# Second bias on POOL, norm additions two tiles later, and the splat weights made in the opening

### What does this kernel compute?

```python
x = L0_attn_token_embeddings                      # (2, 1024, 128), float32
xn = _layernorm(x)
x = x + _L0_attn_ref(xn, ...) + _L0_ffn_ref(xn, ...)
xn = _layernorm(x)
x = x + _L1_attn_ref(xn, ...) + _L1_ffn_ref(xn, ...)

def _L0_attn_ref(x, ...):                         # "splat" attention, 64 splats
    d2 = jnp.maximum(x2 + p2[None, None, :] - 2.0 * xp, 0.0)
    gauss = splat_amplitudes * jnp.exp(-0.5 * d2 / (scales * scales))
    attn = jnp.einsum('bis,bjs->bij', gauss, gauss)
    attn = attn / (jnp.sum(attn, axis=-1, keepdims=True) + EPS)
    return jnp.einsum('btd,de->bte', jnp.einsum('bij,bjd->bid', attn, v), Wo)

def _L0_ffn_ref(x, ...):
    x = x + _msa(_layernorm(x, ln1_w, ln1_b), w_qkv, w_proj)     # 16 heads of 8, full softmax
    x = x + _moe_mlp(_layernorm(x, ln2_w, ln2_b), ...)           # best of 8 experts, 128 -> 512 -> 128
    return x

def _L1_attn_ref(x, ...):                         # 16 x 16 window of pairs of keys, 16 heads
    A = jnp.einsum('bshd,bsjhd,bskhd->bshjk', Q, K_win, Kp_win) / jnp.sqrt(jnp.float32(D))
    ...
    out = Z.reshape(b, s, OUT_DIM) @ Wo.T + x
    return (out - mu) / jnp.sqrt(var + LN_EPS) * gamma + beta

def _L1_ffn_ref(hidden_states, ...):              # best of 8 experts
    h = jax.nn.gelu(jnp.einsum('td,edf->etf', x, w1) + b1[:, None, :], approximate=False)
    y = jnp.einsum('etf,efd->etd', h, w2) + b2[:, None, :]
    return chosen expert's y * scores
```

### What was edited?

The bias of the second experts is no longer three bfloat16 rows that TensorE multiplies by ones: it is loaded on all partitions, and POOL copies the tile's expert row (`take_b2`) and adds it to the tile (`add_b2`) before it sends it. In the second experts the results of the early tiles are copied out by VectorE and not by ScalarE, the norm additions begin two tiles later, go one to a tile, and the last ones stand behind the last tile. The first norm's rows are made by ScalarE and not by POOL, and turning them, the squared distances and the Gauss weights move from the splat chain to the opening, between units 7 and 18; the scores now wait for these weights. The first 26 units use a ring of four banks. The parts are stored by head group, group 0 first and the others behind its loads, and the columns of the weights are ordered to suit. What is cut below is where buffers lie, and code that only moves.

```diff
...
 RAWS = 4
+V_BANK = (7, 7, 0, 1)
...
 PROJECT_FROM = 4
-NORM_TILES = (2, 1, 1) * 4
+NORM_TILES = (0, 0) + (1,) * 9 + (0, 0)
 EW = HID + FT * D
...
 SC, MX, MXN, YB = 0, 4, 3, 7
+LEAD_MX, LEAD_MXN, LEAD_R = 4, 4, 52
 MSA_BANK = (4, 5, 7, 1)
...
     return X * (2 * UNITS + 1) - (X > 0) + i + (X > 0 and i >= 2 * TURN_AT)
+def ring_bank(r):
+    return LEAD_MX + r % LEAD_MXN if r < LEAD_R else MX + r % MXN
+def ring_before(r):
+    return next((q for q in range(r - 1, -1, -1) if ring_bank(q) == ring_bank(r)), -1)
...
-        def store_parts(i):
+        def store_parts(i, g, s_name="parts_stored4"):
             w, c = QK_ITEMS[i]
-            to = (ks_d if w else qs_d)[c].rearrange("j d h t -> (d h) j t")
-            load(to, parts[:, w, :, c * CH:(c + 1) * CH], f"parts_stored{min(i, EARLY + 1)}")
+            to = (ks_d if w else qs_d)[c, g].rearrange("j d h t -> (d h) j t")
+            load(to, parts[g * HG * DK:(g + 1) * HG * DK, i], s_name)
...
             sp.wait_ge(sem("early_parts"), i + 1)
-            store_parts(i)
+            store_parts(i, 0, f"parts_stored{i}")
         sp.wait_ge(sem("parts_stored0"), 16)
...
         sp.wait_ge(sem("late_parts"), 1)
-        store_parts(3)
+        store_parts(EARLY, 0, "parts_stored3")
         sp.wait_ge(sem("parts_stored3"), 16)
...
         load_rest(0)
-        for G in range(1, RING):
+        for i in range(EARLY + 1):
+            for g in range(1, NG):
+                store_parts(i, g)
+        sp.wait_ge(sem("parts_stored4"), (EARLY + 1) * (NG - 1) * 16)
+        load_group(1)
+        sp.wait_ge(sem("maxrow_in"), 16)
+        for G in range(2, RING):
             load_group(G)
...
+            if tag == "m1":
+                pool.wait_ge(sem("b2_in"), 16)
+            def add_b2(n):
+                pool.wait_ge(sem("tile_ys_ready"), n + 1)
+                pool.wait_ge(sem("b2_taken"), n - FIRST_TILE[tag] + 1)
+                pool.tensor_tensor(ys[:, n % ER, :], ys[:, n % ER, :], b2_now[:, n % 2], ALU.add) \
+                    .then_inc(sem("b2_added"), 1)
+            def take_b2(n):
+                e = pool.value_load(tile_expert[0:1, n:n + 1], min_val=0, max_val=E - 1)
+                pool.tensor_copy(b2_now[:, n % 2], b2_rows[:, bass.ds(e * D, D)]).then_inc(sem("b2_taken"), 1)
             def send(turn, u):
-                pool.wait_ge(sem("tile_ys_ready"), turn * XR + (u + 1))
+                if tag == "m1":
+                    add_b2(turn * XR + u)
+                    if turn * XR + u + 1 < FIRST_TILE[tag] + MTILES:
+                        take_b2(turn * XR + u + 1)
+                    pool.wait_ge(sem("b2_added"), turn * XR + u - FIRST_TILE[tag] + 1)
+                else:
+                    pool.wait_ge(sem("tile_ys_ready"), turn * XR + (u + 1))
                 pool.indirect_dma_start(
...
+            if tag == "m1":
+                take_b2(FIRST_TILE[tag])
             for n in range(FIRST_TILE[tag], FIRST_TILE[tag] + MTILES):
...
                     .then_inc(sem("empty_ready"), 1)
-                pool.wait_ge(sem("ln_scale"), B)
-            if 2 <= X < 2 + B:
-                first_norm(X - 2)
-            if X == 2 + B:
-                split_b2()
             if X % QH == 1 and RING <= (X + 3) // QH < GROUPS:
...
         act.activation(wgs[:, 1:2], wgs[:, 0:1], ACT.Sqrt).then_inc(sem("wg_norm"), 1)
+        act.wait_ge(sem("splat_in"), 64)
+        act.activation(scol[:, 0:1], splat_ls[:], ACT.Exp).then_inc(sem("splat_scale"), 1)
         for i in range(1, LATE):
...
         take_v(3)
+        def first_norm(c):
+            for t in range(4 * c, 4 * c + 4):
+                b, j = divmod(t, MT)
+                last = act.activation(xn_tok[:, t, :], x_tok[:, t, :], ACT.Identity, scale=lnb[:, b, 6, j:j + 1],
+                                      bias=lnb[:, b, 2, j:j + 1])
+            last.then_inc(sem("xn_ready"), 1)
+        def take_xnT(c):
+            act.wait_ge(sem("xnT_in_psum"), c + 1)
+            if c >= 2:
+                act.wait_ge(sem("d2_in_psum"), c - 1)
+            act.activation(xn_turned[:, c % 2, 0], ps[:, 2 + c % 2, :], ACT.Copy)
+            act.activation(xn_turned[:, c % 2, 1], ps[:, 2 + c % 2, :], ACT.Square).then_inc(sem("xnT_ready"), 1)
+        def take_d2(c):
+            cs = slice(c * CH, (c + 1) * CH)
+            act.wait_ge(sem("d2_in_psum"), c + 1)
+            act.activation(gaussT[:, cs], ps[0:S, c % 2, :], ACT.Relu, bias=scol[:, 4:5]).then_inc(sem("gauss_steps"), 1)
+            act.wait_ge(sem("gauss_steps"), 2 * c + 1)
+            act.activation(gaussT[:, cs], gaussT[:, cs], ACT.Exp, scale=scol[:, 3:4]).then_inc(sem("gauss_steps"), 1)
+            act.wait_ge(sem("gauss_steps"), 2 * c + 2)
+            act.activation(gaussT[:, cs], gaussT[:, cs], ACT.Copy, scale=splat_amp[:]).then_inc(sem("gaussT_ready"), 1)
+        act.wait_ge(sem("splat_scale2"), 2)
+        for c in range(NCH):
+            first_norm(c)
+        act.wait_ge(sem("early_parts"), EARLY)
+        take_xnT(0)
+        take_xnT(1)
+        for i in range(EARLY):
+            act.wait_ge(sem(f"parts_stored{i}"), 16)
+        act.wait_ge(sem("parts_stored4"), (EARLY + 1) * (NG - 1) * 16)
+        take_d2(0)
+        take_xnT(2)
+        take_d2(1)
+        take_xnT(3)
+        take_d2(2)
+        take_d2(3)
...
             r = ring_place(X, 2 * u)
-            if r >= 2:
-                pe.wait_ge(sem("ring_taken"), r - 1)
+            if ring_before(r + 1) >= 0:
+                pe.wait_ge(sem("ring_taken"), max(ring_before(r), ring_before(r + 1)) + 1)
+            if ring_bank(r) == YB or ring_bank(r + 1) == YB:
+                pe.wait_ge(sem("v_taken"), QH)
+                pe.wait_ge(sem("gate1_w_steps"), 4)
             for half, (keys, at) in enumerate(((Ks, h * T), (Kh, h * CH))):
                 side = slice(half * HALF, half * HALF + MXK)
-                pe.matmul(ps[:, MX + (r + half) % MXN, :],
+                pe.matmul(ps[:, ring_bank(r + half), :],
                           Qs[side, slot, (qh * HG + h) * CH + q * P:(qh * HG + h) * CH + (q + 1) * P],
...
                 pe.wait_ge(sem("ksrows_one"), 16)
-                pe.wait_ge(sem("raw_taken"), LATE)
+                pe.wait_ge(sem("gaussT_ready"), NCH)
             if pair == 0 and m == 0:
...
                 pe.wait_ge(sem("v_taken"), NCH)
+                pe.wait_ge(sem("ring_taken"), max(r for r in range(LEAD_R) if ring_bank(r) == YB) + 1)
             for h in range(HG):
...
             mm.then_inc(sem("pv_done"), 1)
+        TURN_AFTER, D2_AFTER = (7, 8, 12, 15), (10, 13, 16, 18)
+        def turn_xn(c):
+            pe.wait_ge(sem("xn_ready"), c + 1)
+            pe.wait_ge(sem("raw_taken"), LATE)
+            if c >= 2:
+                pe.wait_ge(sem("xnT_ready"), c - 1)
+            for t in range(4 * c, 4 * c + 4):
+                m = pe.transpose(ps[:, 2 + c % 2, (t % 4) * P:(t % 4 + 1) * P], xn_tok[:, t, :], ident[:])
+            m.then_inc(sem("xnT_in_psum"), 1)
+        def distances(c):
+            pe.wait_ge(sem("xnT_ready"), c + 1)
+            if c < 2:
+                pe.wait_ge(sem("v_taken"), NCH)
+                pe.wait_ge(sem("splat_scale2"), 2)
+            else:
+                pe.wait_ge(sem("gaussT_ready"), c - 1)
+            pe.matmul(ps[0:S, c % 2, :], splatT[:], xn_turned[:, c % 2, 0], start=True, stop=False)
+            pe.matmul(ps[0:S, c % 2, :], ones[:, 0:S], xn_turned[:, c % 2, 1], start=False, stop=True) \
+                .then_inc(sem("d2_in_psum"), 1)
...
                 v_products(U - LATE + 5)
+            if U in TURN_AFTER:
+                turn_xn(TURN_AFTER.index(U))
+            if U in D2_AFTER:
+                distances(D2_AFTER.index(U))
         for n in range(HALVES * MT + 1):
...
                 expert_gelu(tag, turn * XR + u, u % ER, func, copies is not None)
-                if copying and turn * XR + u > n0:
-                    copies.results(turn, u - 1)
...
             if t % 4 == 0:
-                pe.wait_ge(sem("xn_ready"), t // 4 + 1)
-            m = pe.transpose(ps[:, t // 4, (t % 4) * P:(t % 4 + 1) * P], xn_tok[:, t, :], ident[:])
-            if t % 4 == 3:
-                m.then_inc(sem("xnT_in_psum"), 1)
-        route_counts("m0", 7)
-        pe.wait_ge(sem("splat_scale2"), 1)
-        for c in range(NCH):
-            cs = slice(c * CH, (c + 1) * CH)
-            pe.wait_ge(sem("xnT_ready"), c + 1)
-            pe.matmul(ps[0:S, c, :], splatT[:], xnT[:, cs], start=True, stop=False)
-            pe.matmul(ps[0:S, c, :], ones[:, 0:S], xsqT[:, cs], start=False, stop=True) \
-                .then_inc(sem("d2_in_psum"), 1)
-        for t in range(NT):
-            if t % 4 == 0:
                 pe.wait_ge(sem("gaussT_ready"), t // 4 + 1)
...
                     m = pe.matmul(ps[:, 4 + s, 0:D], hid[:, s, f, :], wcur[:, s, HID + f * D:HID + (f + 1) * D],
-                                  start=f == 0, stop=f == FT - 1 and tag == "m0")
```

(83 more changed lines are left out.)

61 lines of the change are left out of this document (25 added, 36 removed).

### What did one profiled run look like?

One profiled execution on the slowest core, in us unless ns is written; L12 is line 12 of the kernel. 1 busy time (PEld: TensorE's weight loads), 2 busy tenths in 40 slices (PEclk: granted clock), 3 DMA queues, 4 the chain that ended last, 5 costly groups with the idle time before them and its releaser, 6 DMA issues.

```text
span 1010.8 us, 21699 instructions
## 1 busy us (share of the span) xinstructions
PE 905.0 (90%) x8008; PEld 455.0 (45%) x8008; DVE 801.4 (79%) x1663; ACT 607.2 (60%) x926; POOL 446.5 (44%) x691
## 2 busy tenths in 40 slices
PE   3649999999999999987958899999999999997984
PEld 2202222222222222757955455555555555554974
DVE  6589999999999992544664798899999998986364
ACT  6206777777777778470326466566666666655832
POOL 3042124000000005042540389997878778785342
PEclk9559999999999999975988899999999999998998
DMA  4333712021221000501226111110000000001113
GB/s 124 104 98 77 153 49 65 9 72 30 43 60 27 1 1 1 168 29 51 66 82 201 38 33 36 37 31 23 28 23 28 26 25 29 23 18 33 41 38 102
DMA packets 70717, 53.59 MB, mean 53 GB/s; under 512 B 8628, under 2 KB 64932, under 8 KB 70613
## 3 DMA queue, kind: packets, MB, share of 16 engines
q1 hardware_dynamic: 67445, 46.73, 17.5%
q0 software_dynamic: 3168, 5.48, 1.8%
HBM read 38.21 MB, written 13.69 MB: 51 GB/s over the span
## 4 chain that ended last, share of the span: by engine, by line
PE 71%; DVE 10%; POOL 7%; ACT 5%; issue 4%; DMA 2%; SPq 1%; DVEq 0%; ACTq 0%; POOLq 0%
PE ps L1249 12%; PE ps L1233 11%; PE ps L1200 9%; PE ps L1568 8%; PE ps L1531 8%; PE ps L1401 4%; PE ps L1411 4%; PE ps L1544 3%; PE ps L1519 3%; DVE mx_halves L1742 3%; PE ps L1552 2%; POOL arena L783 1%; DVE z_and_den L2028 1%; POOL arena L765 1%; ACT arena L941 1%
## 5 line engine op out<-in xcount | busy, mean ns | idle before, releaser
L1742 DVE TENSOR_REDUCE mx_halves<-ps 128x1 f32<-128x512 f32 x512 | 329.6, 686 | 25.3 <-PE ps L1200 20.3
L941 ACT ACTIVATE arena<-ps 128x1024 f32<-128x1024 f32 x256 | 248.1, 1021 | 109.7 <-PE ps L1233 109.5
L1991 DVE TENSOR_REDUCE key_max<-ps 128x64 f32<-128x1024 f32 x128 | 156.5, 1223 | 26.6 <-PE ps L1531 20.7
L1249 PE MATMUL ps<-arena 128*32 128x512 f32 x1024 | 136.9, 607 | 0.6 <-ACT arena L941 0.6
L1074 ACT ACTIVATE arena<-ps 128x1024 f32<-128x1024 f32 x128 | 131.0, 1024 | 9.0 <-PE ps L1552 7.1
L1233 PE MATMUL ps<-arena 123*128 123x512 bf16 x512 | 135.6, 386 | 0.3
L1531 PE MATMUL ps<-arena 64*128 64x256 f32 x1024 | 132.0, 377 | 1.1 <-POOL arena L765 1.0
L1083 ACT ACTIVATE xnT_and_red<-ps 128x256 f32<-128x256 f32 x128 | 49.1, 383 | 129.8 <-DVE xnT_and_red L2020 127.2
L1200 PE MATMUL ps<-arena 48*128 48x512 bf16 x512 | 105.5, 409 | 24.0 <-DVE mx_halves L1742 21.0
L676 POOL CAST max_parts<-neg_max 128x16 bf16<-128x16 f32 x16 | 3.1, 194 | 253.8 <-DVE neg_max L1731 240.3
L1200 PEld LDWEIGHTS ps<-arena 48*128 48x128 bf16 x512 | 24.7, 93 | 180.6 <-DVE mx_halves L1742 168.4
(11 more groups left out here) (300 smaller groups left out, 1300.8 us busy)
## 6 DMA issues: line engine op xcount, KB each, us to landing
arena<-v_padded SPq DMA_DIRECT2D x128, 64.0 KB
arena<-in_L_ffn_w SPq DMA_DIRECT2D x2, 2048.0 KB, 9.7
arena<-in_L_ffn_w SPq DMA_DIRECT2D x16, 256.0 KB, 6.1
m_tokens_sorted<-xnT_and_red SPq DMA_DIRECT2D x2, 1548.0 KB, 15.2
arena<-m_tokens_sorted SPq DMA_DIRECT2D x48, 64.5 KB, 1.9
arena<-q_parts SPq DMA_DIRECT2D x32, 96.0 KB
arena<-q_parts SPq DMA_DIRECT2D x80, 32.0 KB
arena<-k_parts SPq DMA_DIRECT2D x24, 96.0 KB
```

Source lines behind the costliest of these rows:

```text
L941: act.activation(probs[:, k % 2, 2 * pair:2 * pair + 2, :], ps[:, 2 * pair:2 * pair + 2, :], ACT.Exp, scale=SCALE) \
L1249: mm = pe.matmul(ps[32 * h:32 * h + 32, YB, :], Vg[:, G % RING, m, h, :], probs[:, n % 2, h, :], start=m == 0, stop=m == MT - 1)
L1742: dve.tensor_reduce(mxh[:, X % 2, i % 2, i // 2:i // 2 + 1], ps[:, MX + r % MXN, :], AX, ALU.max, negate=True).then_inc(sem("ring_taken"), 1)
L1991: dve.tensor_reduce(cmax[:, n % 2].rearrange("p (g s) -> p g s", s=TB), ps[:, t:t + 2, :].rearrange("p a (g s j) -> p (a g) s j", s=TB, j= ...
```

### How long did it take before?

| stage of the profiled execution | span, us | PE busy | DVE busy | ACT busy | POOL busy | granted clock |
|---|---|---|---|---|---|---|
| opening, 0 to 50 | 50 | 26.86 | 27.95 | 24.44 | 9.23 | 0.78 |
| opening and first scores, 50 to 100 | 50 | 36.68 | 44.54 | 18.36 | 17.63 | 0.71 |
| attention, 150 to 200 | 50 | 49.27 | 48.39 | 37.34 | 12.42 | 1.00 |
| splat and scatter, 440 to 480 | 40 | 31.14 | 12.94 | 11.61 | 17.77 | 0.62 |
| second experts, 940 to 980 | 40 | 36.03 | 20.09 | 24.83 | 17.18 | 0.96 |
| end, 980 to 1011 | 31 | 17.03 | 16.95 | 7.99 | 8.71 | 0.84 |

### What was predicted before the run?

It took three places with separate limits: VectorE in the opening, the splat chain then scatter before first experts, VectorE's wait for POOL's power in second experts. Stated sum: 1011.5 + 3 - 4 - 4 - 2.5 + 1 = 1004.0 us, range 997.0 to 1010.5.

### What happened to the run time?

The kernel now needs 1.3% less time.

The changed kernel takes 999.0 us (median of 4 runs, 995.9 to 1002.3) against 1011.95 us for the kernel before beside it: ratio 0.987, 95% interval 0.9835 to 0.9905, so about 13 us less. Its runs scatter over 6 us, those of before over 3 us. The profiled execution took 998.48 us.

A forecast was written before the change was run, and what follows sets the result against it.

The forecast's parts named there:

- 3 us lost in the opening: Opening, units 7 to 18: sixteen transposes and eight float32 matmuls put between units lose 3 us, net of smaller first stores.
- 4 us gained by the splat weights: Between attention and first experts: weights made early start the splat chain some 12 us sooner; first tile near 463.6 us.
- 4 us by the norm additions: Second experts: VectorE's 3.29 us wait for POOL's power should be over two tiles later, about 4 us gained.
- 2.5 us by the bias: Second experts: bias matmul, 0.16 us for each of 24 tiles, leaves TensorE; with last norm additions moved, 2.5 us gained.
- 1 us lost at the end: End of second experts: the last tile's addition on POOL stands on the end, 1 us lost.
- the early part of the opening: Start of the opening: smaller first stores bring the first unit perhaps 1 us forward.
- the forecast took 4 us for it: Opening: a distance step of float32 matmuls between units could take TensorE about 4.1 us.
- the forecast's worst case: Opening: distance steps of 4.1 us outlast the four banks' 2.7 us of VectorE work; some 2 us lost four times.
- 0.6 us a tile: Second experts: POOL's addition and copy beside each send, estimated at 0.6 us a tile.

### Why was the prediction right in its range and wrong in two of its steps?

**The main causes of the measured outcome.** The change gains 13 us, 14.1 us between the two traces. One of the two largest gains lies in the second experts, where the norm additions begin two tiles later: put back to where they were, the kernel took 1005.4 us, 5.7 us more by the ratios, and that round of experts 70.4 us and not 65.4 us. The other is the fourth PSUM bank of the first ring, in the opening: with three banks the kernel took 1004.98 us, 5.6 us more. The fourth bank pays for the splat weights that are made there, and the first units and the products between them end 2.9 us earlier. Between scores and first experts the splat chain no longer holds the first tile: that stretch is 391.9 us on average over six traces without the work there, 395.9 us over two with it. The bias on POOL costs 3.6 us. These pieces act on one another and do not simply add up.

**The forecast.** It was 1004.0 us, range 997.0 to 1010.5 us; 999.0 us lies inside. Its terms (3 us lost in the opening, 4 us gained by the splat weights, 4 us by the norm additions, 2.5 us by the bias, 1 us lost at the end) add up to 1005.0 us and not to the 1004.0 us that it states, so they forecast 6.5 us of gain where 13 were measured. For the second experts they gave 5.5 us and the traces 5.2 us (6.0 us less to the last send, 0.8 us more behind it). That is luck, since one term there was too small and another had the wrong sign.

**The opening: forecast 3 us lost, measured 2.8 us won. This step failed.** It took VectorE for the limit, at 1.35 us for each unit's pair, and so gave the fourth bank no gain of its own, only a buffer for the inserted work. It also put the early part of the opening at 1 us. The table cuts the opening at the first unit behind the last float32 product that stands between the first units; every inserted transpose stands behind that point.

| kernel | wait for the first keys, us | first two products, us | unit behind the last product at | from there to the first scores |
|---|---|---|---|---|
| before | 3.0 | 2.07, 2.08 | 42.4 | 29.8 |
| before, ring of four banks | 3.2 | 2.08, 2.08 | 41.8 | 26.9 |
| changed | 2.2 | 1.65, 1.98 | 39.5 | 30.0 |
| changed, norm additions at once | 2.8 | 2.07, 2.08 | 41.9 | 29.9 |
| changed, bias on TensorE | 1.5 | 1.13, 1.12 | 37.2 | 33.0 |
| changed, ring of three banks | 2.0 | 1.43, 2.07 | 38.8 | 35.0 |
| changed, no splat weights | 1.1 | 1.12, 1.13 | 37.6 | 25.9 |
| changed, no splat weights, three banks | 1.8 | 1.12, 2.07 | 39.8 | 29.6 |

What limited the ring of three was the handoff. TensorE can refill only one bank while VectorE reads the pair, and each unit goes around a loop of a matmul, a semaphore and a reduction: units stood 1.39 us apart at half clock, 1.20 us at full clock (40.95 to 42.15 us in the kernel with three banks and no weights). With four banks they stood 1.20 us apart at half clock too. The last column, one execution a row, shows the fourth bank's worth: 2.9 us in the kernel before, 3.7 us in the changed one without the weights, 5.0 us in the changed one. It also shows that the inserted work was sized about right where the forecast took 4 us for it: it costs 4.1, 4.0 and 7.1 us with four banks, and 5.4 us with three. One pair of distance products (1.97 and 1.92 us) empties all four banks, as the forecast's worst case had said. So behind the cut the changed kernel stands where the kernel before stood, 30.0 against 29.8 us, and the 2.8 us are won ahead of it.

There the first unit comes 0.2 to 1.6 us earlier in the six traces with the new stores than in the two with the old ones, which fits the forecast's 1 us. What it left out is that the products behind a shorter wait run at a higher clock:

```profile
32.37 0.61 PE L1200 MATMUL ps<-arena 48*128 48x512 bf16 x2 [3.00 <-DMA arena<-k_parts]
32.91 2.07 PE L1151 MATMUL ps<-z_and_den,wqkv 128*128 128x512 f32 x2
```

These rows are the kernel before. The changed kernel without the weights waited 1.1 us and took 1.12 us for the same product, and over the eight rows of the table the two products together take longer the longer the wait was. The Trainium skill, page "TensorE: Matmul & The Clock Gate", section "HAM oscillation — how this bites in real kernels", tells of matmuls that run cold after a wait for data; these two traces agree with it, 2.07 us against 1.12 us for the same product. How much of this a single execution catches is partly chance: three kernels with the same stores, ring and weights reach the cut at 37.2, 39.5 and 41.9 us. Which of the stores, the order of loads or the small operations in front shortened the wait was not separated.

**Moving the splat weights: forecast 4 us gained, measured 4.0 us in that stretch. Right,** and for the reason given: in the kernel before the first tile waited for a copy of the splat result, and now it waits 11.9 us in TensorE's row for rows that POOL's sixteen sends release, which is the floor of this stage. No run made the move alone; the 4.0 us compare the kernels with the work there and those without. The price in the opening is 4.0 to 7.1 us, so the move paid for itself at best. The kernel without any of the weight work, which keeps the gain of the stretch and is spared the price, was by the middle 4.5 us faster than the changed one, but the intervals of the two overlap (0.9787 to 0.9865 and 0.9835 to 0.9905). Whether the weights were better left where they were, beside the new ring, stays open; that kernel was not run.

**The norm additions: forecast 4 us, measured 5.0 us. Right, a little small.** With additions at once the second experts took 70.4 us to the last send, against 65.4 us on average over four traces without. The table cuts this round at starts of tiles.

| kernel | first 12 tiles, us | next 2 | next 9 | last tile to last send |
|---|---|---|---|---|
| before | 32.1 | 10.1 | 21.7 | 6.6 |
| changed | 29.1 | 3.9 | 23.0 | 8.5 |
| changed, norm additions at once | 29.1 | 11.1 | 22.3 | 8.0 |
| changed, bias on TensorE | 31.0 | 4.4 | 19.9 | 6.5 |

The pause is the second column: VectorE stood 4.2 us before POOL's power of 3 us and TensorE 4.6 us before VectorE. The forecast left out what the pause does behind it: the next eight matmuls took 1.82 us in the kernel before, where such eight take 1.06 us later, and the granted clock over 930 to 980 us was 0.93 with the pause and 1.00 without. Later additions take 7.2 us out of these two tiles, and 1.2 us come back behind them, where POOL now lags.

**The bias on POOL: forecast 2.5 us gained and 1 us lost, measured 3.6 us lost. This step failed.** With the bias matmul back on TensorE the same stretch took 61.8 us, not 65.4 us, and the kernel 996.4 us. The early tiles did gain: 2.8 us each with a projection beside them, against 3.1 us with the bias matmul, 1.9 us over the first twelve. Then POOL's addition (0.52 us), copy (0.34 us), send (1.05 us) and the gaps between them filled a tile's time, so that POOL's idle time before VectorE's results fell from 30.8 to 5.9 us. Once the power has held it for 2.95 us, from 950.40 us, it never waits for a result again: its last 15 sends start every 2.1 us from 954.25 to 983.70 us, and they alone set when the last result leaves. From 925 to 986 us POOL's send, addition and copy are 41% of the chain that ended last, where in the kernel with the matmul TensorE's hidden and result products are 72% of it. The table shows what that costs against the matmul, 3.1 us in the nine tiles and 2.0 us at the end. POOL stood 2.7 us behind when the last tile was ready: VectorE's copy of it starts at 980.97 us and the send at 983.70 us, where in the kernel with the matmul the send starts 0.6 us after the copy does. VectorE's own additions, which read two SBUF inputs, rose from 352 to 443 ns, and some of its copies waited for a stored result, 1.7 to 7.3 us in all in the four kernels with the bias on POOL and late additions. The forecast had POOL's added work at 0.6 us a tile, where it measures 0.86 us, and charged it only at the end. The Trainium skill, page "SBUF — State Buffer", section "SBUF: two separate sides", says that VectorE operations with two SBUF inputs and GpSimd operations that read SBUF exclude each other on a shared port pair; the trace agrees with it, 443 against 352 ns.

**The bias and the norm additions together.** With the additions at once the round took as long with the bias on POOL as in the kernel before (70.4 and 70.5 us): 3.0 us were won in the first twelve tiles and lost behind them. There POOL waits for VectorE again after the pause (1.5 us at 965.3 us), so it has caught up, which it never does in the changed kernel. That is why the two effects, 5.0 us won and 3.6 us lost, do not add up to the 6.0 us of that stretch. Two kernels with the same bias matmul still differ by 1.1 us over the first twelve tiles (32.1 and 31.0 us); that VectorE and not ScalarE copies out the early results there belongs to the change too, and no run took it back alone.

**What stays open.** The 2.1 us between the two rounds of experts. Over eight traces that stretch took 456.6 to 463.7 us in no order that the edits explain, about as much as the runs of one kernel scatter (6.4 us in the changed kernel, 8.0 us in the one with three banks). The granted clock goes with it: over the 10 us from 90 us behind the first expert tile it was 0.83 to 1.00 in the three traces of 456.6 to 458.5 us and 0.66 to 0.71 in the five of 460.5 to 463.7 us. What sets it there was not found.

### What carries over to other kernels?

When two engines hand buffers back and forth, compare the distance between starts with each engine's own time: a unit of 0.61 us and two reductions of 0.6 us each that recur every 1.39 us are limited by the loop through the ring. One more buffer then brings them to the 1.2 us of the slower engine, and so did the full clock of the faster one. Work that is moved to fill an idle engine must be smaller, piece by piece, than what the ring in front of the limiting engine holds. Before small work is moved to POOL, add its operations and gaps to its sends: if the sum comes near the time of a tile, POOL cannot catch up after any pause, it will lag at the end, and VectorE slows beside it. And add the terms of a forecast twice: a total can come out right with two of its terms wrong.

### What did the runs show of the hardware?

- With three PSUM banks TensorE's clock set the pace of a stage in which TensorE was busy less than half the time: 1.20 us a unit at full clock, 1.39 us at half. With four it did not: 1.20 us at a granted clock of 0.51.
- The same float32 product of 512 columns took 2.07 or 2.08 us where TensorE had waited 2.8 to 3.2 us for the first keys (three kernels), and 1.12 or 1.13 us where it had waited 1.1 to 1.8 us (three kernels).
- A VectorE addition with two SBUF inputs of 128x128 float32 took 443 ns on average in the kernel in which POOL adds and copies too and 352 ns in the one in which it only sends; the mean of POOL's indirect sends was 1045 ns in the first and 984 ns in the second.
- POOL's power on 16 columns took 2.95 to 3.28 us, three times the 0.97 us of a send.
